# A two-layer graph convolution in split fp32: the low halves of h move from VectorE to GpSimd, and three engines' orders change

## What was changed

Of the four h_lo pieces of a pair GpSimd now makes three (batch +2 chunk 0, batch +3 both chunks) and VectorE one (batch +2 chunk 1). The waits in `sum_low` are counted anew. The lists of ScalarE, GpSimd and VectorE are reordered in `opening` and in `pair`; TensorE's program is the same.

```diff
--- before.py
+++ after.py
@@ -484,27 +484,27 @@
 
             def pair(s):
                 norm_h(s, 3, 0)
+                high_h(s, 3, 0)
                 norm_h(s, 3, 1)
-                high_h(s, 3, 0)
                 relu_half(s, 0, 0)
                 high_h(s, 3, 1)
+                relu_half(s, 0, 1)
                 small_r8(s, 0)
-                relu_half(s, 0, 1)
                 count_positive(s, 0)
                 high_r(s, 0, 0)
                 relu_tops(s, 0)
                 copy_sums(s, 2)
+                high_r(s, 0, 1)
+                norm_h(s, 4, 0)
                 relu_tops(s, 1)
-                high_r(s, 0, 1)
                 relu_half(s, 1, 0)
-                norm_h(s, 4, 0)
+                high_h(s, 4, 0)
+                fix_cols(s, 0)
                 high_r(s, 1, 0)
                 relu_half(s, 1, 1)
                 norm_h(s, 4, 1)
-                fix_cols(s, 0)
+                high_h(s, 4, 1)
                 fix_cols(s, 1)
-                high_h(s, 4, 0)
-                high_h(s, 4, 1)
                 high_r(s, 1, 1)
 
             def opening():
@@ -516,37 +516,37 @@
                 high_h(one, 3, 0)
                 norm_h(one, 3, 1)
                 high_h(one, 3, 1)
+                norm_h(two, 2, 0)
                 act.wait_ge(consts_loaded, 48)
                 nc.scalar.activation(w_hi[:], w_t[:], ACT.Copy).then_inc(w_ready, 1)
                 copy_sums(one, 2)
-                norm_h(two, 2, 0)
+                count_positive(two, 0)
+                norm_h(two, 2, 1)
                 high_h(two, 2, 0)
-                norm_h(two, 2, 1)
                 high_h(two, 2, 1)
-                count_positive(two, 0)
                 norm_h(two, 3, 0)
+                norm_h(two, 3, 1)
                 high_h(two, 3, 0)
-                norm_h(two, 3, 1)
                 high_h(two, 3, 1)
                 act.wait_ge(consts_done, 5)
                 small_r8(two, 0)
                 relu_half(two, 0, 0)
+                copy_sums(two, 2)
+                high_r(two, 0, 0)
+                relu_half(two, 0, 1)
+                relu_half(two, 1, 0)
+                norm_h(two, 4, 0)
+                high_r(two, 0, 1)
                 relu_tops(two, 0)
-                high_r(two, 0, 0)
-                copy_sums(two, 2)
-                relu_half(two, 0, 1)
+                high_r(two, 1, 0)
                 relu_tops(two, 1)
-                high_r(two, 0, 1)
-                relu_half(two, 1, 0)
-                high_r(two, 1, 0)
                 relu_half(two, 1, 1)
-                norm_h(two, 4, 0)
-                high_r(two, 1, 1)
                 norm_h(two, 4, 1)
                 high_h(two, 4, 0)
                 high_h(two, 4, 1)
                 fix_cols(two, 0)
                 fix_cols(two, 1)
+                high_r(two, 1, 1)
 
             opening()
             run_pairs(act, pair)
@@ -632,10 +632,11 @@
 
             def pair(s):
                 low_h(s, 2, 0)
+                low_h(s, 3, 0)
                 low_h(s, 3, 1)
                 fix_tops(s, -2)
+                power(s, 4)
                 keep_flag(s, 0)
-                power(s, 4)
                 fix_tops(s, -1)
                 gather(s, 2)
 
@@ -647,11 +648,11 @@
                 pool.wait_ge(w_ready, 1)
                 nc.gpsimd.tensor_tensor(w_lo[:], w_t[:], w_hi[:].bitcast(F32), ALU.subtract).then_inc(w_ready, 1)
                 first_power(3)
+                keep_flag(two, 0)
                 pool.wait_ge(q["h_lo_pool"], 2)
                 low_h(two, 2, 0)
                 gather(one, 2)
                 low_h(two, 3, 1)
-                keep_flag(two, 0)
                 power(two, 4)
                 gather(two, 2)
 
@@ -822,8 +823,9 @@
                 if not s.has(off, B):
                     return
                 e, sl = (s.k + off) % 2, (s.k + off) % HS
-                dve.wait_ge(q["h_lo_pool"], s.val(1, off, 1))
-                dve.wait_ge(q["h_lo_vec"], s.val(1, off, 1))
+                dve.wait_ge(q["h_lo_pool"], s.pair(off, 3, 1 if e else -1))
+                if e == 0:
+                    dve.wait_ge(q["h_lo_vec"], s.pair(off, 1, 3))
                 dve.wait_ge(q["fv_ready"], s.pair(off - 2, plus=1))
                 nc.vector.tensor_tensor(lo_sum[e][:], h_lo[:, sl, 0].bitcast(F32), h_lo[:, sl, 1].bitcast(F32),
                                         ALU.add).then_inc(q["lo_summed"], 1)
@@ -915,94 +917,93 @@
                 bn(zero, 4, 1)
                 bn_end(zero, 4)
                 first_variance(0)
+                first_shift(0)
                 bn(zero, 5, 0)
-                first_shift(0)
                 bn(zero, 5, 1)
                 bn_end(zero, 5)
+                first_low(0, 0)
                 first_variance(1)
-                first_low(0, 0)
                 first_high(0, 1)
-                first_shift(1)
                 bn(one, 4, 0)
                 bias_parts()
+                first_shift(1)
+                bn(one, 4, 1)
                 first_low(0, 1)
-                bn(one, 4, 1)
+                bn_end(one, 4)
                 first_low(1, 0)
-                bn_end(one, 4)
-                first_low(1, 1)
                 first_variance(2)
                 bn(one, 5, 0)
+                first_shift(2)
+                first_low(1, 1)
                 bn(one, 5, 1)
-                first_shift(2)
+                bn(two, 4, 0)
                 top_first(one, 2)
                 bn_end(one, 5)
                 top_drop(one, 2)
                 first_variance(3)
                 top_rest(one, 2)
+                first_shift(3)
                 top_next(one, 2)
                 top_find(one, 2)
-                first_shift(3)
                 top_clamp(one, 2)
                 low_h(two, 2, 1)
-                bn(two, 4, 0)
                 bn(two, 4, 1)
+                low_h(two, 3, 0)
+                bn(two, 5, 0)
+                sum_top(two, 0)
+                bn(two, 5, 1)
                 bn_end(two, 4)
-                sum_top(two, 0)
-                low_h(two, 3, 0)
                 small_vectors(two, 0)
-                bn(two, 5, 0)
-                bn(two, 5, 1)
-                bn(two, 6, 0)
                 bn_end(two, 5)
-                low_r(two, 0, 0)
+                variance(two, 4)
+                shift(two, 4)
                 top_first(two, 2)
-                variance(two, 4)
                 top_drop(two, 2)
                 top_rest(two, 2)
+                top_next(two, 2)
+                top_find(two, 2)
+                low_r(two, 0, 0)
+                top_clamp(two, 2)
                 low_r(two, 0, 1)
-                top_next(two, 2)
-                shift(two, 4)
-                top_find(two, 2)
-                top_clamp(two, 2)
+                bn(two, 6, 0)
                 low_r(two, 1, 0)
                 fix(two, 0)
                 fix(two, 1)
                 out_half(two, 0, 0)
 
             def pair(s):
+                out_half(s, -2, 1)
+                sum_top(s, 0)
+                low_h(s, 2, 1)
+                low_r(s, -1, 1)
+                sum_low(s, 2)
+                small_vectors(s, 0)
                 bn(s, 4, 1)
-                sum_top(s, 0)
-                out_half(s, -2, 1)
+                bn(s, 5, 0)
+                copy_delta(s, 0)
                 bn_end(s, 4)
-                low_r(s, -1, 1)
-                small_vectors(s, 0)
-                low_h(s, 2, 1)
-                low_h(s, 3, 0)
-                sum_low(s, 2)
-                copy_delta(s, 0)
-                bn(s, 5, 0)
                 bn(s, 5, 1)
+                bn_end(s, 5)
                 sum_low(s, 3)
                 out_half(s, -1, 0)
                 low_r(s, 0, 0)
-                bn_end(s, 5)
+                variance(s, 4)
                 top_first(s, 2)
-                variance(s, 4)
                 top_drop(s, 2)
+                shift(s, 4)
+                top_rest(s, 2)
                 out_half(s, -1, 1)
-                top_rest(s, 2)
-                shift(s, 4)
-                least_flag(s)
                 top_next(s, 2)
                 fix(s, 0)
                 top_find(s, 2)
+                top_clamp(s, 2)
+                least_flag(s)
                 low_r(s, 0, 1)
-                top_clamp(s, 2)
+                fix(s, 1)
                 low_r(s, 1, 0)
-                fix(s, 1)
                 out_first(s)
+                last_delta(s)
                 bn(s, 6, 0)
-                last_delta(s)
 
             def closing(s):
                 low_r(s, -1, 1)
```

## What the kernel has to compute

```python
h = relu(layernorm(x))                   # along the 1024 nodes
fv = mean over the 256 rows of h         # one value per node
sim = outer(nf, nf)                      # nf = fv / |fv|
idx = top_k(sim, 9)[1:]                  # 8 neighbours of each node
A = symmetric 0/1 matrix of idx, with ones on the diagonal
# graph layer, twice: (A / degree) @ (h.T @ W.T + b); relu after the first
out = x + second_layer(first_layer(h))
```

## The kernel as it stood

| | before |
|---|---|
| time, median of 3 | 443.42 us |
| profiled execution, its own time | 443.83 us |
| its span | 442.0 us |
| TensorE busy | 427.5 us (97%) |
| VectorE busy | 407.8 us (92%) |
| ScalarE busy | 351.7 us (80%) |
| GpSimd busy | 192.2 us (43%) |

### Profiler output for the unedited kernel

The page is one execution under the profiler, slowest core; times in us unless marked ns, Lnnn a source line. Parts: engine busy times, 40 slices in busy tenths (PEclk is TensorE's granted clock), DMA queues, the critical chain, the costliest instruction groups (busy, mean ns, idle before and its releaser), DMA issues.

```text
span 442.0 us, 7913 instructions
## 1 busy us (share of the span) xinstructions
PE 427.5 (97%) x2022; PEld 342.2 (77%) x2022; DVE 407.8 (92%) x690; ACT 351.7 (80%) x689; POOL 192.2 (43%) x582
## 2 busy tenths in 40 slices
PE   6798999999999999999999999999999999999996
PEld 6386778688787878878787887878788787878884
DVE  6989999999999999999999999999999999878454
ACT  3699978879798897979799797969979796994550
POOL 1243453625545452544554353464445346443112
PEclk9599999999999999999999999999999999999999
DMA  8910025264372627245270725427162632212225
GB/s 318 411 62 2 1 92 195 96 212 170 122 260 95 199 88 285 95 172 208 95 270 28 271 95 205 175 96 283 42 246 92 234 147 96 96 76 116 96 95 195
DMA packets 18346, 67.75 MB, mean 153 GB/s; under 512 B 1424, under 2 KB 1808, under 8 KB 18320
## 3 DMA queue, kind: packets, MB, share of 16 engines
q1 hardware_dynamic: 18320, 67.44, 41.5%
HBM read 33.88 MB, written 33.55 MB: 153 GB/s over the span
## 4 chain that ended last, share of the span: by engine, by line
PE 80%; DVE 9%; DMA 4%; issue 4%; ACT 2%; POOL 0%; DVEq 0%; POOLq 0%; SPq 0%; ACTq 0%
PE ps_main L1032 68%; PE ps_fv L1126 9%; DVE stats L721 3%; PE ps_top L1103 3%; DMA x_sb<-x_in 2%; DMA out<-x_sb 1%; DVE h_lo L809 1%; ACT h_f L413 1%; DVE lo_sum L828 1%; ACT h_hi L423 1%; PE ps_main L1043 1%; PE ps_fv L1032 1%; DVE found L698 1%; DVE sim_rest L687 1%; DVE top L693 1%
## 5 line engine op out<-in xcount | busy, mean ns | idle before, releaser
L472 ACT ACTIVATE r_f<-ps_main,relu_bias 128x1024 f32<-128x1024 f32 x64 | 71.3, 1114 | 51.3 <-PE ps_main L1032 46.1
L573 POOL TENSOR_TENSOR h_lo<-h_f,h_hi 128x1024 fp32r<-128x1024 f32 x30 | 76.6, 2553 | 63.4 <-ACT h_hi L423 63.2
L797 DVE SCALAR_TENSOR_TENSOR x_sb<-ps_main,bias,x_sb 128x1024 f32<-128x1024 f32 x62 | 78.9, 1274 | 7.5 <-PE ps_main L1032 6.1
L413 ACT ACTIVATE h_f<-x_sb,neg_mr,rstd 128x1024 f32<-128x1024 f32 x64 | 78.9, 1235 | 8.2 <-DVE neg_mr L740 8.2
L817 DVE SCALAR_TENSOR_TENSOR r_lo<-r_f,r,r_hi 128x1024 fp32r<-128x1024 f32 x64 | 81.9, 1279 | 0.5 <-ACT r_hi L482 0.3
L721 DVE BATCH_NORM_STATS2 stats<-x_sb 128x6 f32<-128x512 f32 x128 | 79.0, 676 | 2.8 <-DMA x_sb<-x_in 2.8
L1032 PE MATMUL ps_main<-h_hi,w_lo 128*128 128x512 f32 x256 | 80.4, 395 | 0.7 <-DVE x_sb L797 0.7
L1032 PE MATMUL ps_main<-h_hi,w_hi 128*128 128x512 f32 x256 | 79.2, 391 | 0.0
L600 POOL TENSOR_TENSOR cols<-h_hi,h_lo 128x2 f32 x256 | 41.3, 203 | 83.2 <-issue 48.5
L1032 PE MATMUL ps_main<-r_hi,w_lo 128*128 128x512 f32 x248 | 76.9, 391 | 0.0
L1032 PE MATMUL ps_main<-r_hi,w_hi 128*128 128x512 f32 x248 | 76.5, 390 | 0.0
(11 more groups left out here) (79 smaller groups left out, 492.6 us busy)
## 6 DMA issues: line engine op xcount, KB each, us to landing
x_sb<-x_in SPq DMA_DIRECT2D x30, 1024.0 KB, 5.1
out<-x_sb SPq DMA_DIRECT2D x30, 1024.0 KB, 4.3
x_sb<-x_in SPq DMA_DIRECT2D x4, 512.0 KB, 4.8
out<-x_sb SPq DMA_DIRECT2D x3, 512.0 KB, 2.7
out<-x_sb SPq DMA_DIRECT2D x2, 256.0 KB, 3.1
w_t<-w_t_in SPq DMA_DIRECT2D x1, 256.0 KB, 8.2
ident<-ident_in SPq DMA_DIRECT2D x1, 64.0 KB, 16.9
bias<-b_in SPq DMA_DIRECT2D x2, 1.0 KB, 7.8
```

The lines of the kernel that those rows point to most:

```text
L413: nc.scalar.activation(h_f[:, bb % HS, c], x_sb[:, bb % XS, c], ACT.Relu, bias=neg_mr[:, g, e, c:c + 1], scale=rstd[:, g, e, c:c + 1], acc ...
L472: nc.scalar.activation(r_f[:, e, m], ps_main[:, m * N:(m + 1) * N], ACT.Relu, bias=relu_bias[:, g, m, e:e + 1], scale=1.0 / DEG ** 2, accu ...
L573: nc.gpsimd.tensor_tensor(h_lo[:, bb % HS, c], h_f[:, bb % HS, c], h_hi[:, bb % HS, c].bitcast(F32), ALU.subtract).then_inc(q["h_lo_pool"], 1)
L797: nc.vector.scalar_tensor_tensor(out=part, in0=half, scalar=bias2[:, m:m + 1], in1=part, op0=ALU.add, op1=ALU.add).then_inc(q["out_done"], 1)
```

## On the chip

Change in run time: +16.4%.

| | before | after |
|---|---|---|
| time, median | 443.70 us (4 runs) | 516.72 us (4 runs) |
| ratio, 95% interval | | 1.164 (1.161 to 1.167) |
| span of the profiled execution | 442.0 us | 513.6 us |
| TensorE busy | 427.5 us (97%) | 455.1 us (89%) |
| VectorE busy | 407.8 us (92%) | 439.4 us (86%) |

A forecast was written before the change was run, and what follows sets the result against it. TensorE was taken to bound the kernel from about 90 us on. 443.4 - 1.3 (first pair) + 0.3 (opening) = 442.4 us, range 440.8 to 446.5.

The forecast's parts named there:

- None of the reordered engines sets that rate: Middle of the kernel: TensorE sets the pairs' rate, about 25.5 us apart, so the middle can't get shorter.
- Removing an h_lo of 1.22 us takes 1.22 us off VectorE.: Every pair: one h_lo of 1.22 us removed from VectorE, one of about 2.5 us added to GpSimd.
- Less work on VectorE gives back nearly all of the 1.3 us that the loop's first pairs lose.: First pair to the second's group of 72 matmuls: 1.3 us lost where VectorE is behind, nearly all expected back.
- The added subtraction fits into GpSimd's wait of 4.61 us.: GpSimd's wait for ScalarE before its second h_lo takes the added one; corrections, stores and loads behind it hardly move.
- The lists.: Reordered engine lists: no effect on the pairs' rate claimed; gains only in opening and first pair, possible loss a new stall.
- The opening, 0.3 us later.: Opening: batch 3's halves earlier, batch 1's coefficients later, low halves of r behind the top-k chain; put at 0.3 us later.
- The strongest way to slower: Every pair: VectorE's lo_sum or TensorE waits for GpSimd's low halves; 0.25 us in 15 pairs adds 3.8 us, about 447.

The follow-up runs named there:

- the move alone: The kernel before with its orders kept, only the third piece of h_lo moved from VectorE to GpSimd (sum_low's waits counted as in the change): 457.62 us, ratio 1.032.
- the orders alone: The changed kernel with its new orders, but the third piece of h_lo given back to VectorE, right behind small_vectors: 469.90 us.

## Review

### Why the prediction was wrong

The prediction was 442.4 us, 1 us faster, in a range up to 446.5; measured were 516.7 us for 443.7 before.

**The main cause.** GpSimd's additional subtraction of h_lo runs at the same time as VectorE's r_lo, which reads two SBUF operands and is held until GpSimd's instruction ends: it takes 3.42 us where it took 1.23. The subtraction before that one holds VectorE's remaining h_lo, which the new order of the list puts beside it: 2.01 us where it took 1.22. That is 3 us of holding a pair, for 1.2 us of work taken away. The held instruction ends 1.08 to 1.09 us after GpSimd's, in each of the four cases read. r_lo stands ahead of relu_bias, the bias that ScalarE needs for r_f, and TensorE waits some 3.1 us a pair for r_f. When GpSimd's second subtraction was made to wait until VectorE had written relu_bias, with nothing else changed, r_lo was back at 1.27 us and the kernel took 467.8 us. So two thirds of the loss, 49 of 73 us, hang on that one overlap, the slow clock that follows the waits included (below). By the Trainium skill, page SBUF — State Buffer, section "Who interferes with whom", a VectorE instruction with two SBUF inputs contends with a GpSimd instruction that reads SBUF, and the one that issues second is blocked until the first finishes. The trace agrees: r_lo ends 1.09 us after GpSimd's instruction, and the statistics instructions, which read one operand, took their usual 2.46 us for four beside two subtractions.

**Step by step.**

- *"None of the reordered engines sets that rate"*, the rate of the pairs. This step failed first. TensorE does set the rate before, but from its nine tenths or more I took the other engines to have room to spare. In one pair of 25.53 us of the kernel before VectorE is busy for 25.26 us: it has 0.27 us to spare. When the move alone added 0.86 us to its busy time, the pair grew by 1.01 us. The row of VectorE's busy tenths on the page, nines for most of the span, said so too.
- *Removing an h_lo of 1.22 us takes 1.22 us off VectorE.* Right only as far as the instruction's own time goes. With only the subtraction moved and the old orders kept, lo_sum was held (3.31 us instead of 1.21), VectorE's busy time per pair rose from 25.26 to 26.12 us, and the kernel took 457.6 us, 13.8 us more than before.
- *Less work on VectorE gives back nearly all of the 1.3 us that the loop's first pairs lose.* Nothing came back. In that same run the stretch from the start of the first pair to the second lo_sum product of the second took 89.41 - 49.23 = 40.18 us, and 88.09 - 49.88 = 38.21 us before: TensorE waited 1.01 and 1.50 us for lo_sum there, and 0.37 us before.
- *The added subtraction fits into GpSimd's wait of 4.61 us.* It fits in GpSimd's time, but that wait is not free for VectorE: there stand h_lo, r_lo and lo_sum, all with two operands in SBUF. GpSimd was not too slow as such: with relu_bias early, and the second and third subtractions held back until the first lo_sum was written, the kernel took 470.0 us, 49.6 less than without that hold.
- *The lists.* Their cost in the loop was put at nothing, on the ground that no reordered engine sets the rate. The new orders with the piece given back to VectorE took 469.9 us, 26 us more than before, 27.27 us a pair. VectorE's busy time rose by 1.0 us, of which 0.7 is h_lo held by GpSimd's first subtraction (1.95 to 1.98 us), and its gaps by 0.7 us (25.53 - 25.26 = 0.3 before, 27.27 - 26.25 = 1.0): instructions that depend on the one just before, such as the copy behind the maximum or idx behind the search, now follow it directly and leave 0.15 us each. These are readings of one pair; no run took the hold of h_lo or the gaps away by itself, and none tried ScalarE's list and VectorE's apart. The place of relu_bias was not it: with relu_bias ahead of r_lo and lo_sum these orders took 473.5 us.
- *The opening, 0.3 us later.* It was 2.1 us later (the loop's first pair starts at 51.99 instead of 49.88 us). A wrong size, and small beside the rest.
- *The strongest way to slower* named a stall of 0.25 us a pair and 447 us, itself above the stated range. A stall per pair was the right kind, but it was 3.08 us, it came by VectorE's held instructions and not by late low halves, and it brought TensorE's clock down.

**The clock.** A wait of about 3.1 us a pair is followed by matmuls at half speed: from 213 to 217 us the granted clock is 0.58 of full, a mix of its two levels (1.2 and 2.4 GHz), and the twelve matmuls take 4.43 instead of 2.72 us. That is 1.7 us a pair; the second to the fourteenth pair of the loop, 13 in all, give about 22 us by this estimate (the first one's matmuls ran at full speed). In the runs where the waits were 1.5 us or less, the clock stayed at 1.00 through the loop. So the 3.1 us of waiting and the 1.7 us of slow matmuls make 4.8 of the 5.1 us by which a pair grew.

**Why the parts don't add up.** The move alone costs 13.8 us and the orders alone 26 us, together 40; both at once cost 73. In the old orders the added subtraction held one instruction by 2.1 us and TensorE waited 0.8 us. In the new ones two instructions are held, by 3 us together, TensorE's wait passes from about 1 us to 3 us, and only then does the clock fall. By the estimate above the slow matmuls are about 22 of the 33 us; no run measured them apart. That the holding falls ahead of relu_bias is not what makes it dear: with relu_bias moved ahead, r_lo and lo_sum were held instead (2.71 and 3.42 us), TensorE waited 3.8 us for lo_sum, and the kernel took 519.6 us. The 24 us that stay when the overlap with r_lo is taken away (467.8 for 443.9 us) are near the 26 us of the orders alone; in that run VectorE's busy time is that of before (25.30 us a pair), its gaps are 1.83 us, and which of them set the pair stays open.

### What to carry to other kernels

Before work is moved between VectorE and GpSimd, or a list of either is reordered, see which VectorE instructions with two SBUF operands will run beside the moved one, and price each with up to GpSimd's whole instruction (here 2.4 us for a saving of 1.2); put it beside instructions that read one operand, as the statistics here. Read every engine's busy time in a window of one period: a period of 25.53 us in which VectorE is busy for 25.26 has two bottlenecks, though the page's chain of waits gives TensorE 80% and VectorE 9% of the span. And when a moved wait costs the same elsewhere, as relu_bias moved to the front did (519.6 us against 516.7), the wait was a symptom: look at what holds the engine up.

### What the runs showed of the hardware that I had not expected

- The holding is whole and goes both ways: a 1.2 us instruction of VectorE took up to 3.42 us, and two subtractions of GpSimd that ran around VectorE's h_lo took 5.74 us, but 4.76 us where VectorE only took statistics. Which of the two starts first decides: with the new orders, the piece back on VectorE and relu_bias early, VectorE's h_lo started at 335.70 us and took its 1.22 us, and GpSimd's, started at 335.72, took 3.46 us for 2.40.
- The operation is not what matters. x_sb, which VectorE makes by the same operation as r_lo (scalar_tensor_tensor) but with one operand in PSUM, the accumulation memory, took 1.26 us wholly inside GpSimd's subtraction (204.44 us); r_lo, with both in SBUF, took 3.42.
- A wait of TensorE of 2.96 us in the loop's first pair was followed by matmuls at full speed (61.63 us, 0.73 us for two), one of 3.08 us later by matmuls at half speed (121.63 us, 1.22 us for two). The length of the wait alone does not tell: one of 2.86 us in the fourteenth pair was followed by slow ones too (459.76 us, 1.05 us for two), and with relu_bias early one of 3.78 us was followed by two at full speed (255.51 us, 0.68 us) and then by slow ones (257.27 us, 1.05 us for two). After the waits of at most 1.5 us in the other runs the clock stayed full.
